# An edge sort, an LSTM loop and a final sum rewritten in one graph network kernel

### What is the reference?

```python
x_proj = jnp.einsum('btd,gd->btg', x, W_ih) + b_ih + b_hh     # 6250 x 1024, all steps at once
def step(carry, xp):                                          # 6250 steps, one after the other
    h, c = carry
    gates = xp + h @ W_hh.T
    i, f, g, o = jnp.split(gates, 4, axis=-1)
    c = jax.nn.sigmoid(f) * c + jax.nn.sigmoid(i) * jnp.tanh(g)
    h = jax.nn.sigmoid(o) * jnp.tanh(c)
...
g = argmax(lstm_out @ W_lin.T + b_lin)        # 0 or 1 for each step
w = g * lstm_out
inc = jnp.cumsum(w, axis=1)
return 2.0 * lstm_out + (inc - w) * fw_att + (inc[:, -1:, :] - inc) * bw_att
```

### Which lines change?

It has four parts. In `stage_scatter` the 78 rounds are cut into seven parts of 3, 4, 8, 13, 16, 17 and 17 rounds, and the square root comes after the sixth. In `stage_project` the order of the gates stays as it is (i, f, g, o), and three DMAs load the weights and the biases. In `stage_lstm` f has a bank of its own and comes first, i and g share one, and h is waited for once. All activations are tanh (sigmoids are made of it). A scan over ten columns, five for each c, computes the cell on VectorE: its operands are tanh(i) and tanh(g), written by one ScalarE instruction, the product of f and the cell by GpSimd, and the cell itself, which ScalarE copies for the next step. tanh(c) and h are one instruction each. The wake matmuls have 512 columns, the rounds ahead of the loop are gone, and the activation that loads the table ahead of the loop is a tanh. In `stage_finish` the two attention products are written as one: VectorE makes the gated value, the running sum, the total times bw_att and h less fw_att times the value; ScalarE multiplies the running sum by fw_att - bw_att and adds the total's part, beside the last of these; VectorE adds the two.

```diff
-    g["parts"] = 6
+    g["parts"] = (3, 4, 8, 13, 16, 17, 17)
...
-    ROOT_AT = 3
+    ROOT_AT = 5
...
-                place(c, c * W, W if c < PARTS - 1 else W + REST)
+                place(c, START[c] * SU, ITS[c] * SU + (REST if c == PARTS - 1 else 0))
...
-            for tile, src in rows:
-                for to, of in ((0, 0), (HD, 2 * HD), (2 * HD, HD), (3 * HD, 3 * HD)):
-                    sp.dma_start(gates(tile)[:, :, to:to + HD], gates(src)[:, :, of:of + HD]).then_inc(loaded, 16)
+            sp.dma_start(w[:, :, :], g["L1_ffn_W_ihT"].rearrange("(c p) n -> p c n", p=P)).then_inc(loaded, 16)
+            sp.dma_start(b_ih[:, :], g["L1_ffn_b_ihP"].to_broadcast([P, 4 * D])).then_inc(loaded, 16)
+            sp.dma_start(b_hh, g["L1_ffn_b_hhP"].to_broadcast([P, 4 * D])).then_inc(loaded, 16)
...
+    SC = 5
+    d = sb("ls_d", [P, 2, 2 * SC + 1])
+    cell = sb("ls_cell", [P, 2 * SC])
...
+    wake = sb("ls_wake", [P, 512], BF16)
+    d1, d0 = d[:, 0, 1:2 * SC + 1], d[:, 1, 0:2 * SC]
+    c_now = cell[:, SC - 1:2 * SC:SC]
...
                 for k in range(PER):
-                    pool.wait_ge(cell_ready, i * (2 * PER) + (2 * k + 2))
-                    pool.wait_ge(fi_act, i * PER + (k + 1))
-                    nc.gpsimd.tensor_tensor(kept_part[:, :], fi[:, k % 2, 1, :], cell[:, :], ALU.mult).then_inc(cell_in, 1)
+                    pool.wait_ge(f_act, i * PER + (k + 1))
+                    nc.gpsimd.tensor_tensor(d1[:, 2:2 * SC:SC], tf[:, :], c_now, ALU.mult).then_inc(scan_in, 1)
...
-            for n in range(WARM):
-                for j in range(4):
-                    nc.tensor.matmul(g["ps"][6][32 * j:32 * j + 1, 0:WAKE], wake[:, 0:1], wake[:, :], start=True, stop=True, tile_position=(0, 32 * j))
...
-                        nc.tensor.matmul(g["ps"][6][32 * j:32 * j + 1, 0:WAKE], wake[:, 0:1], wake[:, :], start=True, stop=True, tile_position=(0, 32 * j))
-                    for c in range(2):
-                        pe.wait_ge(h_ready, i * (2 * PER) + (2 * k + c + 1))
...
+                        nc.tensor.matmul(g["ps"][6][32 * j:32 * j + 1, :], wake[:, 0:1], wake[:, :], start=True, stop=True, tile_position=(0, 32 * j))
+                    pe.wait_ge(h_ready, i * PER + (k + 1))
...
+                            m = nc.tensor.matmul(banks_f[s][32 * j:32 * j + 1, 0:HD], ht[:, v, c, 1:2], w[:, c, j, HD:2 * HD],
                                                  start=False, stop=c == 1, tile_position=(0, 32 * j))
+                    m.then_inc(gates_ready, 1)
+                    for r, lo in ((0, 0), (1, 2 * HD)):
+                        for c in range(2):
+                            for j in range(4):
+                                m = nc.tensor.matmul(banks_ig[s][32 * j:32 * j + 2, 0:HD], ht[:, v, c, 1 - r:3 - r], w[:, c, j, lo:lo + HD],
+                                                     start=False, stop=(r, c) == (1, 1), tile_position=(0, 32 * j))
...
+                    nc.scalar.activation(tf[:, :], tf_cols[:, 0:33:32], ACT.Tanh).then_inc(f_act, 1)
                     act.wait_ge(turned, i * (3 * PER) + (3 * k + 2))
-                    nc.scalar.activation(tg[:, s, :], g_cols[:, 0:33:32], ACT.Tanh).then_inc(cell_in, 1)
+                    nc.scalar.activation(d[:, :, 2:3 + SC:SC], ti_cols[:, :].rearrange("p (c m) -> p m c", c=2)[:, 0:2, :], ACT.Tanh).then_inc(scan_in, 1)
                     act.wait_ge(turned, i * (3 * PER) + (3 * k + 3))
...
-                    act.wait_ge(cell_in, i * (2 * PER) + (2 * k + 2))
-                    for c in range(2):
-                        nc.scalar.activation(tc[:, c:c + 1], tg[:, s, c:c + 1], ACT.Tanh, bias=kept_part[:, c:c + 1], scale=fi[:, s, 0, c:c + 1]).then_inc(tc_ready, 1)
-                    for c in range(2):
-                        nc.scalar.activation(cell[:, c:c + 1], tg[:, s, c:c + 1], ACT.Identity, bias=kept_part[:, c:c + 1], scale=fi[:, s, 0, c:c + 1]).then_inc(cell_ready, 1)
+                    nc.scalar.activation(to[:, :], to_cols[:, 1:34:32], ACT.Tanh)
+                    act.wait_ge(scanned, i * PER + (k + 2))
+                    nc.scalar.activation(tc[:, :], c_now, ACT.Tanh).then_inc(tc_ready, 1)
+                    nc.scalar.copy(d1[:, 3:2 * SC:SC], c_now)
...
-                    for c in range(2):
-                        dve.wait_ge(tc_ready, i * (2 * PER) + (2 * k + c + 1))
-
-                        vec.scalar_tensor_tensor(out=ht[:, k % (2 * LU), c:c + 1, 1], in0=to[:, c:c + 1], scalar=1.0, in1=tc[:, c:c + 1],
-                                                 op0=ALU.add, op1=ALU.mult).then_inc(h_ready, 1)
+                    vec.transpose(to_cols[:, :], banks_o[s][:, 0:HD]).then_inc(turned, 1)
+                    dve.wait_ge(scan_in, i * (2 * PER) + (2 * k + 2))
+
+                    vec.tensor_tensor_scan(cell[:, :], d0, d1, 0.0, ALU.mult, ALU.add).then_inc(scanned, 1)
+                    dve.wait_ge(tc_ready, i * PER + (k + 1))
+
+                    vec.scalar_tensor_tensor(out=ht[:, k % (2 * LU), :, 1], in0=to[:, :], scalar=1.0, in1=tc[:, :],
+                                             op0=ALU.add, op1=ALU.mult).then_inc(h_ready, 1)
...
+                nc.scalar.activation(inc[:, :], inc[:, :], ACT.Identity, scale=diff[:, c:c + 1], bias=last[:, c:c + 1]).then_inc(scaled, 1)
...
-                link(vec.tensor_tensor(tmp[:, :], inc[:, :], tmp[:, :], ALU.subtract))
-                link(vec.scalar_tensor_tensor(out=h, in0=tmp[:, :], scalar=fw[:, c:c + 1], in1=h, op0=ALU.mult, op1=ALU.add))
-                link(vec.tensor_scalar(tmp[:, :], inc[:, :], inc[:, N - 1:N], None, ALU.subtract))
-                link(vec.scalar_tensor_tensor(out=h, in0=tmp[:, :], scalar=nbw[:, c:c + 1], in1=h, op0=ALU.mult, op1=ALU.add))
+                vec.tensor_tensor(last[:, c:c + 1], inc[:, N - 1:N], bw[:, c:c + 1], ALU.mult).then_inc(totalled, 1)
+                link(vec.scalar_tensor_tensor(out=h, in0=tmp[:, :], scalar=nfw[:, c:c + 1], in1=h, op0=ALU.mult, op1=ALU.add))
+                dve.wait_ge(scaled, c + 1)
+                link(vec.tensor_tensor(h, h, inc[:, :], ALU.add))
```

More of the change, by code:

```diff
@@ L161, in stage_scatter @@
     PARTS = g["parts"]
-    IT = FULL // PARTS
-    W = IT * SU
-    ROOT_AT = 3
+    ITS, PARTS = PARTS, len(PARTS)
+    START = [sum(ITS[:c]) for c in range(PARTS)]
+    W = max(ITS) * SU
+    ROOT_AT = 5
     src = sb("src_i", [P, EC], I32)
@@ L269, in _ @@
                     stage_half(0, 1)
-                with act.Fori(0, IT - (c == 0)) as t:
-                    restage(t, c * IT + (c == 0))
+                with act.Fori(0, ITS[c] - (c == 0)) as t:
+                    restage(t, START[c] + (c == 0))
                 if c == ROOT_AT:
@@ L1198, in link @@
                 dve.wait_ge(step, n[0])
-            dve.wait_ge(loaded, 16 * 16)
+            dve.wait_ge(loaded, 16 * 3)
             link(vec.tensor_tensor(b_ih[:, :], b_ih[:, :], b_hh, ALU.add))
             for row in (w[:, 0, :], w[:, 1, :], b_ih[:, :]):
-                for a, b in ((0, HD), (2 * HD, 4 * HD)):
+                for a, b in ((0, 2 * HD), (3 * HD, 4 * HD)):
                     v = row.rearrange("p (j k) -> p j k", j=4)[:, :, a:b]
@@ L1263, in stage_lstm @@
 def stage_lstm(nc, sb, sem, g):
-    R, WAKE, WARM = 8, 256, 24
+    R = 8
     w = sb("ls_w", [P, 2, 4, D])
@@ L1368, in _ @@
             vec.memset(xp[:, :, :], 0.0).then_inc(zeroed, 1)
-            vec.memset(sel[:, :, :], 0.0).then_inc(selected, 1)
-            dve.wait_ge(selected, 1)
+            vec.memset(sel[:, :, :], 0.0).then_inc(h_ready, 1)
+            vec.memset(cell[:, :], 0.0)
+            vec.memset(d[:, :, :], 0.0).then_inc(scanned, 1)
+            dve.wait_ge(h_ready, 1)
             for j in range(4):
                 for r in range(2):
-                    vec.tensor_copy(sel[:, :, 32 * j + r], g["ident"][:, 2 * j + r:2 * j + r + R * (LU - 1) + 1:R]).then_inc(selected, 1)
-            vec.memset(cell[:, :], 0.0).then_inc(cell_ready, 2)
+                    m = vec.tensor_copy(sel[:, :, 32 * j + r], g["ident"][:, 2 * j + r:2 * j + r + R * (LU - 1) + 1:R])
+            m.then_inc(zeroed, 1)
+            vec.memset(ht[:, :, :, :], 0.0)
             vec.memset(wake[:, :], 1.0)
-            vec.memset(ht[:, :, :, :], 0.0).then_inc(h_ready, 2)
+            dve.wait_ge(scanned, 1)
+            vec.memset(d1[:, 0:2 * SC:SC], 1.0)
+            vec.memset(d0[:, 1:2 * SC:SC], 1.0)
+            vec.memset(d0[:, 3:2 * SC:SC], 1.0)
+            vec.memset(d0[:, 4:2 * SC:SC], 0.5)
             dve.wait_ge(w_loaded, 16)
@@ L1387, in _ @@
                     dve.wait_ge(gates_ready, i * (3 * PER) + (3 * k + 1))
-                    vec.transpose(fi_cols[:, :], banks_fi[s][:, 0:HD]).then_inc(turned, 1)
+                    vec.transpose(tf_cols[:, :], banks_f[s][:, 0:HD]).then_inc(turned, 1)
                     if k % LU == 0:
@@ L1405, in stage_finish @@
     bl = sb("fi_bl", [P, 2])
-    fw, bw, nbw = sb("fi_fw", [P, 2]), sb("fi_bw", [P, 2]), sb("fi_nbw", [P, 2])
```

(19 more changed lines are left out.)

49 lines of the change are left out of this document (17 added, 32 removed).

### What does the profiler show before the change?

How to read it: one execution, slowest core, us unless ns; L and a number is a source line. 1 busy time by engine, 2 the same in 40 slices (tenths; PEclk the granted TensorE clock), 3 DMA queues, 4 the chain that set the end, 5 groups by cost and what they waited for, 6 DMA issues and landing times. The chain is left out here.

```text
span 23775.9 us, 1202241 instructions
## 1 busy us (share of the span) xinstructions
PE 18943.2 (80%) x481588; PEld 14164.2 (60%) x481693; DVE 11366.3 (48%) x41867; ACT 13347.7 (56%) x52653; POOL 7750.5 (33%) x12838
## 2 busy tenths in 40 slices
PE   0000555578887777899999999999999999999998
PEld 0000333343335666677777777777777777777776
DVE  7500333357776555544444444444444444444445
ACT  0000000148883111477777777777777777777775
POOL 4776777327777777000000000000000000000000
PEclk9999777799998888999999999999999999999999
DMA  1000333200002333100000000000000000000000
GB/s 37 1 12 28 104 104 105 53 13 2 2 2 70 99 99 97 53 2 2 2 2 2 2 2 2 2 2 2 2 2 2 2 2 2 2 2 2 2 2 12
DMA packets 379687, 554.41 MB, mean 23 GB/s; under 512 B 187354, under 2 KB 264574, under 8 KB 378238
## 3 DMA queue, kind: packets, MB, share of 16 engines
q0 software_dynamic: 263728, 455.21, 7.5%
q1 hardware_dynamic: 115918, 98.72, 1.3%
HBM read 493.23 MB, written 60.22 MB: 23 GB/s over the span
## 5 line engine op out<-in xcount | busy, mean ns | idle before, releaser
L1318 PE MATMUL banks<-ls_xp,ls_sel 128*128 128x64 f32 x37500 | 5507.3, 283 | 39.5
L1303 POOL TENSOR_TENSOR ls_fc<-ls_fi,ls_cell 128x2 f32<-128x2 f32 x6250 | 1233.3, 197 | 12612.4 <-ACT ls_fi L1349 12612.4
L1318 PEld LDWEIGHTS banks<-ls_xp,ls_sel 128*128 128x128 f32 x37500 | 4653.1, 190 | 809.3 <-issue 153.0
L1327 PE MATMUL banks<-ls_w,ls_ht 128*2 128x64 f32 x200000 | 4275.0, 219 | 343.5 <-DVE ls_ht L1398 0.2
L1359 ACT ACTIVATE ls_cell<-ls_tg,ls_fc,ls_fi 128x1 f32<-128x1 f32 x12500 | 4091.7, 376 | 0.0
L1357 ACT ACTIVATE ls_tc<-ls_tg,ls_fc,ls_fi 128x1 f32<-128x1 f32 x12500 | 4073.1, 373 | 0.1
L1398 DVE SCALAR_TENSOR_TENSOR ls_ht<-ls_to,ls_tc 128x1 f32<-128x1 f32 x12500 | 1997.8, 160 | 4183.5 <-ACT ls_tc L1357 3440.1
L1327 PEld LDWEIGHTS banks<-ls_w,ls_ht 128*2 128x2 f32 x200000 | 2737.6, 83 | 1866.9 <-DVE ls_ht L1398 1417.9
L471 PE MATMUL banks<-ag_rows,ag_pick 128*128 128x256 f32 x3328 | 1197.7, 523 | 3138.6 <-DMA ag_rows<-y_table,ag_idx 3114.7
L1388 DVE STREAM_TRANSPOSE ls_fi_cols<-banks 128x64 f32<-128x64 f32 x6250 | 1563.4, 250 | 3303.0 <-PE banks L1327 3303.0
L471 PEld LDWEIGHTS banks<-ag_rows,ag_pick 128*128 128x128 f32 x3328 | 827.0, 260 | 3508.8 <-DMA ag_rows<-y_table,ag_idx 2499.6
(11 more groups left out here) (287 smaller groups left out, 19933.7 us busy)
## 6 DMA issues: line engine op xcount, KB each, us to landing
ag_rows<-y_table,ag_idx POOLq DMA_INDIRECT x1664
mx_rows<-alpha_dst_table,mx_idx POOLq DMA_INDIRECT x1664
at_rows<-wh_table,at_idx POOLq DMA_INDIRECT x1664
projections<-xp_out SPq DMA_DIRECT2D x49, 512.0 KB, 2.6
rec_table<-st_rec,st_idx POOLq DMA_INDIRECT x1563, 2.1
ls_xp<-projections SPq DMA_DIRECT2D x1250, 20.0 KB
rec_table<-zero POOLq DMA_DIRECT2D x5, 2496.0 KB, 23.0
rec_part<-rec_table SPq DMA_DIRECT2D x5, 2496.0 KB, 20.0
```

The costliest lines, as they stand in the source:

```text
L1318: x = nc.tensor.matmul(bank[:, 0:HD], sel[:, u, :], xp[:, b, lo:lo + HD], start=True, stop=False)
L1327: m = nc.tensor.matmul(banks_fi[s][32 * j:32 * j + 2, 0:HD], ht[:, v, c, 1 - r:3 - r], w[:, c, j, lo:lo + HD], start=False, stop=(r, c) == ...
```

### What were the times without the change?

| | us |
|---|---|
| median of 3 runs | 23,731.0 (23,728.38 to 23,734.69) |
| the profiled execution | 23,777.65 |
| its span, first to last instruction | 23,775.9 |
| `stage_scatter`, GpSimd's first to last scatter | 247.7 to 2277.7 |
| `stage_project`, from its first DMA issue | 9539.4 |
| `stage_lstm`, first to last h product | 9777.1 to 23,610.4 |
| `stage_finish`, from its first DMA issue | 23,611.3 to the end |

### What was predicted before the run?

The prediction took the chain round four engines to bound each loop step. Loop -587, places -33, load -5, loop start -2 and last stage -20 sum to -647 us: median 23,085 us, range 22,940 to 23,620.

### What happened to the run time?

Faster: a run takes 2.6% less time than it did.

| | us |
|---|---|
| before, median (4 runs) | 23,729.69 |
| changed, median (4 runs) | 23,114.93 (23,112.07 to 23,143.61) |
| ratio | 0.9744, 95% interval 0.9727 to 0.9761 |
| changed, the profiled execution | 23,143.61, span 23,141.9 |

The kernel is faster by 2.56%. The profiled execution of the changed kernel is the slowest of its four, 29 us above their median; the profiled one of before lay 48 us above its own. They are read from the scatters of GpSimd, the DMA issues of SP and the products that write h.

The account below looks back on a forecast made before the run.

Parts of the forecast that it names:

- The step: One step of the loop's four-engine chain: four changed terms sum to -0.097 us, giving 2.116 us, -606 us over 6250 steps.
- The scan: New ten-column scan on VectorE in the chain: 0.18 us, plus 0.04 to ScalarE, adding 0.22 us a step.
- Rival (b): In the loop, the scan costs the 0.1 us the other terms leave: 23,671 us, up to 24,109; chance 0.10.
- The turn of the loop: Every ten steps TensorE's fill starts later, its round is 2.145 us, late by 0.03; 625 turns give 19 us back.
- Rival (a): In the loop, h's rows wait for the wake's results on TensorE, making the round 2.20 us: 23,666 us; chance 0.07.
- The loop as a whole: All 6250 steps with the turns' cost: -606 us from the chain, 19 us given back, -587 us.
- The edge places: Scatter stage: -41 us until GpSimd's first scatter, 8 us charged back, -33 us in all, between -41 and -11.
- the dry spell: GpSimd running out of scatters around the second and third parts of the edge places: 8 us charged.
- The load of W_ih: Loading W_ih's table and biases: 16 issues on SP become 3, same bytes; -5 us, between -9 and 0.
- The start of the loop: Ahead of the loop, 24 warm-up rounds (4.2 us) go, first steps run at half clock: -2 us, between -4 and +2.
- The last stage: Final stage: a subtraction and a scalar subtraction leave VectorE for each half, 10 us a half, -20 us.
- Rival (c): Without the warm-up TensorE's clock stays down in the loop, 1.83 us more a step: 35,170 us at worst; chance 0.05.

### Why was the prediction right, point by point?

Predicted were 23,085 us; 23,114.93 came, 30 above and inside the range, and on the predicted side. The profiled span was to fall by 647 and fell by 634.0, 16.7 of it in stages that the change doesn't touch: over twelve executions these took 7241 to 7266 us with the same code, so this is no effect of the change. The terms of the sum:

- **The step: right.** 2.116 predicted, 2.111 measured, by the terms predicted: 0.92 to the transpose of i and g (0.92), 0.24 from tanh to scan (0.24), scan 0.178 (0.18), 0.204 for tanh(c) (0.21). The scan, with the widest bounds, came out on the line through the earlier trace rows; twenty columns confirmed slope and place. Two pieces were isolated: f first, 0.27, and tanh(c) without pointers, 0.19. Rival (b) is out.
- **The turn of the loop: mechanism right, size short.** 0.03 a turn, 19 us, stood in the sum. It is 0.045 or 0.09, 28 or about 53 us. The extra on TensorE was read from one turn as 0.125, and the slack as 0.09; the slack was right, the extra is 0.13 in some executions and 0.17 in others. When the slack was widened by shorter wakes the cost went to nothing, which shows where it comes from. Rival (a) needed a wake that blocks h's rows; they followed it by 0.21, as forecast.
- **The loop as a whole:** -587 predicted; -579.9 between the two profiled executions, the cold steps included, and -590 between the old loop and the new one in the experiments. The dearer turn and the slightly shorter step, some 30 us each, nearly cancel; that part is luck.
- **The edge places: wrong by 24 us,** the largest miss of the sum. The first scatter came 36 us earlier (41 predicted) and the dry spell was 7.6 (8 charged). The step that failed is "from there GpSimd bounds the stage, at 1.262 us a scatter": that pace was read at the earlier trace rows, and over the parts of 260 columns of before it is the same 1.26, but it isn't GpSimd's own whatever VectorE does. Beside the parts of 160, 320 and 340 columns a scatter took 1.30 to 1.36, which gave back about 19 us: -9.5 where -33 stood, a little outside its bounds of -41 and -11. With parts of 260 columns again, 6.3 of the 19 us came back.
- **The load of W_ih: right,** -5.2 (-5).
- **The start of the loop: half right.** The first h product came 2.3 us sooner. The cold steps then cost 9 us in one execution, 0.6 in another: +6.5 or -1.8 together, where -2 stood with ends at -4 and +2. The step at the half clock was 3.71 and not 4.04: TensorE's own distances grew by less than two, from fill to wake 1.47 where 0.81 is usual.
- **The last stage: right,** -20.5 (-20). ScalarE's pass took 5.60, not 4.9, and stayed under the 6.7 beside it.
- **Rival (c)** did not come, but the experiment without wakes shows it as real: 30,441 us, with a round shorter by the wakes. The reason given against it fails there: by the windows TensorE was the bound and never waited, and the clock did not come back. It was the wakes in the loop that kept (c) away, which the prediction did not say.

Of the 30 us by which the median missed, the places carry 24. The rest can't be given to a term: these are read from single executions, and the untouched stages alone vary by 25 us.

### What carries over to other kernels?

A chain that runs round four engines can be forecast to 0.01 us from the distances between starts, if each new hand-over has a row like it. Slack on the engine beside the chain is what loop turns are paid from: count the dearest turn against it, and if it doesn't fit, shorten the filler, not the chain. A pace read from an engine that shares its time with another's loop holds for that loop's length only; before changing the length, look for a stretch of the trace with another one.
